# Another order of TensorE's turns and ScalarE's evictions in a pipelined linear transformer

## The diff under test

On TensorE, turn2 of chunk `two` goes ahead of the values of chunk `now`. On ScalarE, the exponential of q goes ahead of the eviction of the turned queries; the exponential of k goes ahead of the hT2 eviction; and raw(two, 2) goes from before the aT eviction to behind it. The work and the semaphores are the same.

```diff
--- before.py
+++ after.py
@@ -3081,10 +3081,10 @@
                     keys(now)
                 if three.exists:
                     down(three, 3)
+                if two.exists:
+                    turn2(two)
                 if now.exists:
                     values(now)
-                if two.exists:
-                    turn2(two)
                 if one.exists:
                     context(one)
                 if two.exists:
@@ -3151,24 +3151,22 @@
                     features(hT1[:], now.attn(5 * P, 2), s_turn1, s_hT1, now)
                 if one.exists:
                     turned(T_BANK, k_tok[:], s_k_turn, s_k_tok, one)
+                if now.exists:
+                    exponential(q, s_q_less, s_q_exp, now)
                 if one.exists:
                     turned(T_BANK, qT[:], s_q_turn, s_qT, one)
                 if now.exists:
-                    exponential(q, s_q_less, s_q_exp, now)
+                    exponential(k, s_k_less, s_k_exp, now)
                 if two.exists:
                     features(hT2[:], two.ffn(8 * P, 2), s_turn2, s_hT2, two)
-                if now.exists:
-                    exponential(k, s_k_less, s_k_exp, now)
-                if two.exists:
                     raw(two, 0)
                     raw(two, 1)
                 if now.exists:
                     values_out(now, one)
-                if two.exists:
-                    raw(two, 2)
                 if one.exists:
                     turned(C_BANK, aT[:], s_a, s_aT, one)
                 if two.exists:
+                    raw(two, 2)
                     raw(two, 3)
 
             steps(act, step, all_in(act))
```

## The computation

```python
def _linear_attn(q, k, v):
    q = jax.nn.softmax(q, axis=-1)          # over the 16 channels of a head
    k = jax.nn.softmax(k, axis=-2)          # over the 32 tokens of a batch row
    context = jnp.einsum('bhnd,bhne->bhde', k, v)
    return jnp.einsum('bhnd,bhde->bhne', q, context)
# in each of 6 layers
# x = x + linear_attn(heads of layernorm(x) @ wq, wk, wv) @ wo + bo
# x = x + leaky_relu(layernorm(x) @ w1, 0.01) @ w2       (w1: 128 -> 512)
```

## The kernel as it stood

| | |
|---|---|
| median of 3 runs | 4169.41 us (4165.31 to 4170.86) |
| profiled execution | 4170.86 us, its span 4169.1 us |
| busy over the span | PE 84%, VectorE 67%, ScalarE 58%, GpSimd 60% |
| this stage, its matmuls | about 566 to 1414 us |
| 600 to 1360 us, busy (760 us) | PE 723.78, VectorE 502.36, ScalarE 446.52, GpSimd 526.14 us |
| granted TensorE clock there | 1.00 |

### One profiled run, no edit

How to read it: one execution, slowest core, us unless ns; L and a number is a source line. 1 busy time by engine, 2 the same in 40 slices (tenths; PEclk the granted TensorE clock), 3 DMA queues, 4 the chain that set the end, 5 groups by cost and what they waited for, 6 DMA issues and landing times. The chain is left out here.

```text
span 4169.1 us, 119554 instructions
## 1 busy us (share of the span) xinstructions
PE 3506.7 (84%) x44673; PEld 2455.7 (59%) x44674; DVE 2783.9 (67%) x6958; ACT 2401.5 (58%) x5931; POOL 2497.3 (60%) x2841
## 2 busy tenths in 40 slices
PE   7999959999999669698598899978589999786766
PEld 5666637777677447465366666655356666453444
DVE  6888856666666423476445998876778888763655
ACT  6777735555555334286123777764567777543633
POOL 6666657767666553475424777655456666755733
PEclk9999979999999779898699999998689999887968
DMA  2111010000000122101121111110011111000023
GB/s 70 35 35 38 27 67 5 7 10 10 6 7 2 51 63 80 50 17 43 51 72 59 46 40 36 38 62 3 2 43 32 38 32 33 2 2 6 2 85 93
DMA packets 90544, 145.87 MB, mean 35 GB/s; under 512 B 10112, under 2 KB 66816, under 8 KB 89664
## 3 DMA queue, kind: packets, MB, share of 16 engines
q1 hardware_dynamic: 79936, 119.72, 8.9%
q0 software_dynamic: 10240, 20.99, 1.6%
HBM read 109.61 MB, written 31.06 MB: 34 GB/s over the span
## 5 line engine op out<-in xcount | busy, mean ns | idle before, releaser
L2230 POOL TENSOR_TENSOR t_cross_E<-t_cross_E,t_cross_inverse 128x1028 f32<-128x1028 f32 x128 | 243.4, 1902 | 164.0 <-DVE t_cross_inverse L2512 164.0
L2230 POOL TENSOR_TENSOR a_cross_E<-a_cross_E,a_cross_inverse 128x1028 f32<-128x1028 f32 x128 | 243.3, 1901 | 157.1 <-DVE a_cross_inverse L2512 157.1
L2230 POOL TENSOR_TENSOR e_cross_E<-e_cross_E,e_cross_inverse 128x1028 f32<-128x1028 f32 x128 | 243.6, 1903 | 137.1 <-DVE e_cross_inverse L2512 136.6
L3063 PE MATMUL l_psum<-l_ffn_w,l_hidden 128*128 128x128 f32 x1536 | 214.9, 284 | 3.0 <-POOL l_hidden L2936 3.0
L3063 PEld LDWEIGHTS l_psum<-l_ffn_w,l_hidden 128*128 128x128 f32 x1536 | 192.3, 193 | 29.9 <-issue 22.2
L3056 PE MATMUL l_psum<-l_hT,l_ffn_w 128*128 128x512 f32 x384 | 204.1, 634 | 0.9 <-ACT l_hT L3120 0.9
L2500 DVE TENSOR_REDUCE t_cross_negtop<-t_cross_psum 128x2 f32<-128x514 f32 x256 | 165.5, 688 | 48.9 <-PE t_cross_psum L2314 47.4
L2500 DVE TENSOR_REDUCE a_cross_negtop<-a_cross_psum 128x2 f32<-128x514 f32 x256 | 165.2, 687 | 40.9 <-PE a_cross_psum L2309 40.4
L2500 DVE TENSOR_REDUCE e_cross_negtop<-e_cross_psum 128x2 f32<-128x514 f32 x256 | 164.9, 685 | 36.5 <-PE e_cross_psum L2309 35.8
L2915 POOL TENSOR_SCALAR l_normed<-inner,l_moments,l_rstd 128x128 f32<-128x128 f32 x192 | 175.6, 924 | 14.8 <-POOL l_rstd L2909 14.8
L3219 DVE TENSOR_TENSOR inner<-l_psum,inner 128x512 f32<-128x512 f32 x48 | 33.2, 692 | 213.0 <-PE l_psum L3048 213.0
(11 more groups left out here) (757 smaller groups left out, 11855.6 us busy)
## 6 DMA issues: line engine op xcount, KB each, us to landing
a_cross_context<-context SPq DMA_DIRECT2D x32, 546.0 KB, 3.5
e_cross_context<-context SPq DMA_DIRECT2D x32, 546.0 KB, 3.5
t_cross_context<-context SPq DMA_DIRECT2D x32, 546.0 KB, 3.5
u_moe_weights<-pack_u_moe SPq DMA_DIRECT2D x1, 5633.0 KB
slots<-l_blank SPq DMA_DIRECT2D x6, 832.0 KB, 12.2
a_moe_x_slots<-slots SPq DMA_DIRECT2D x26, 192.0 KB
slots<-a_moe_y_slots SPq DMA_DIRECT2D x26, 192.0 KB
c_moe_x_slots<-slots SPq DMA_DIRECT2D x26, 192.0 KB
```

Of the source, the lines that this page charges most:

```text
L2230: pool.tensor_tensor(E[:, n % N], E[:, n % N], spread(inverse[:, n % 4], SK, 2), ALU.mult).then_inc(s_unit, 1)
L3063: last = pe.matmul(psum[:, D_BANK, t * P:(t + 1) * P], hidden[:, f, t * P:(t + 1) * P], c.ffn((NF + f) * P), start=(f == 0 and t == 0), st ...
```

## Expected

The bound was a cycle of VectorE up to the masked context and TensorE from the attend to the next queries; 0.5 + 0.8 = 1.3 us a step, times 47 = 60 us, gave 4229 us; predicted 4226 us, 4198 to 4250.

## Measured

Change in run time: +0.74%.

| | before | after |
|---|---|---|
| median | 4168.82 us (4 runs, 4165.31 to 4170.86) | 4198.39 us (4 runs, 4193.25 to 4206.71) |
| profiled execution, its span | 4170.86 us, 4169.1 us | 4199.95 us, 4198.1 us |
| granted clock, 600 to 1360 us | 1.00 | 1.00 |

The changed kernel is slower: ratio 1.0074, 95% interval 1.0056 to 1.0092, 29.6 us in the medians. The instruction counts are the same as well, so the time is longer waits or longer instructions somewhere.

What follows compares the result with a forecast made beforehand.

Steps and rivals of the forecast that it cites:

- What sets the cycle: In each chunk step: VectorE from the queries' end to the masked context, then TensorE from the attend to the next queries.
- Behind the attend, 0.8 us: The third up block's later copy and relu delay GpSimd's leaky addition, so TensorE's down matmuls start 0.8 us later each step.
- Ahead of the attend, 0.5 us: Exponential of k before hT2's eviction moves the up matmuls by 1.2 us, 0.7 us free: attend 0.5 us later.
- VectorE's stretch was held for fixed: Between the queries' end and the attend: VectorE's order is unchanged, and no change of its work's length was priced.
- the allowance for overlap counted twice: Over the whole kernel: if the terms counted some overlap twice, the time would be some 4195 us.
- The rival, 4137 us: Ahead of the attend, VectorE is spared the wait, at most 0.68 x 47 = 32 us; chance of faster 0.04.

## Afterwards

### Why the prediction was right in direction and twice too large in size

**The main cause.** The change makes the kernel slower by 29.6 us, in a stage of 48 chunk steps, for two reasons of about the same size. Moving the copy and relu of the third up block behind the aT eviction makes GpSimd's leaky addition, and the down matmuls with it, late: alone it cost 16.1 us (4182.87 us against 4166.74 us). The other three moves together cost 13.4 us (the changed kernel with that block put back took 4180.12 us). Their sum is 29.5 us. Of the second part, moving the exponential of k ahead of the hT2 eviction alone gave 13.4 us, so as far as the runs can tell it is the whole of it: hT2 (the second norm, turned), the up matmuls that read it and then the attend are late. turn2's place made no difference in the step (17.54 us with it put back, 17.56 us without).

**What sets the cycle: right.** The step was said to consist of VectorE's work from the end of the queries to the masked context, and TensorE's from the attend to the next queries. The single edits moved the step by what they changed in these two stretches. One thing is to be added: with the exponential of k moved, the attend waits no longer for the masked context but for TensorE's own up matmuls, so the first stretch then leads from VectorE's k through ScalarE's exponential and hT2 to them.

**Behind the attend, 0.8 us: the mechanism was right, the size nearly.** The forecast was that the moved block delays GpSimd's leaky addition, and with it the down matmuls that stand in TensorE's order ahead of the next queries. They stand 7.86 us behind the attend instead of 7.06 us, the 0.80 us forecast, with 0.64 us of listed waiting for GpSimd. At the next queries 0.65 us of it is left, as the turn of the keys follows the down matmuls by 1.00 us instead of 1.12 us and the queries follow that turn by 0.43 us instead of 0.47 us. So 0.15 us of this term did not come out.

**Ahead of the attend, 0.5 us: mis-sized.** The forecast was that the exponential of k holds up hT2, and that 1.2 us of delay less 0.7 us of free time come out at the attend. With that move alone, in the step that was read, the delay was 1.09 us and the free time 0.83 us, so 0.26 us; in the mean over 740 to 1355 us they were 0.99 and 0.75 us, nearly the same difference. The exponential of k started 4.18 us behind VectorE's first row, where 4.27 us was taken. And the two numbers of the forecast weren't of the same steps: the delay was worked out in one step, in which the free time was 0.83 us, and the 0.68 us was a mean over twelve steps, some of which had 0.65 us. The list of waits, too, shows 0.06 us less than there is from the time at which TensorE would have been ready (up's start and the 1.91 us that the up matmuls take ahead of the attend). Of a difference of two numbers of nearly the same size, errors of 0.1 us in each halved the result.

**The step that failed: VectorE's stretch was held for fixed.** The prediction priced the moved block by the wait that it makes and left VectorE's work ahead of the attend as it was. It isn't fixed. In the kernel before, GpSimd's bias addition ran from 956.19 to 957.47, and VectorE's first scaling, begun at 956.84, ended at 957.55: 0.71 us where the others took 0.33 us. When the down matmuls wait, the addition of the attention output and the second norm's moments don't, so GpSimd reaches its bias addition earlier, seen from the queries. In the changed kernel it ended at 969.28, ahead of the scalings at 969.31, and all four took 1.11 us instead of 1.48 us. The Trainium skill, in "SBUF — State Buffer", section "Who interferes with whom", has a rule for this: a VectorE tensor_scalar may run in a mode that needs the port pair it shares with GpSimd, and whichever of the two comes first holds it for its whole instruction while the other blocks. The trace agrees: in 35 of 36 steps of the kernel before, the first scaling ended 0.08 to 0.09 us behind GpSimd's addition, whether it took 0.52 or 0.95 us. Moving only the bias addition ahead, with TensorE's and ScalarE's orders of before, brought the mean scaling from 409 to 339 ns, the step from 16.96 to 16.65 us and the kernel from 4166.74 to 4154.83 us. That gain of 0.31 us is the one that the moved block gives back. With the block moved on top of the earlier bias addition, the kernel took 4185.31 us and the step 17.30 us: now the block costs 0.65 us over the 16.65 us, where it costs 0.34 us over the 16.96 us.

**The sum as measured.** 0.26 us for hT2, 0.65 us behind the attend, less 0.31 us on VectorE, is 0.60 us a step; times 47 that is 28 us, where 1.3 us and 60 us were forecast. The 0.70 us between the two are 0.24 us of the term of hT2, 0.15 us of the term behind the attend and 0.31 us that had no term. The two moves themselves do add up: 13.4 and 16.1 us alone, 29.6 us in the changed kernel. The 4226 us forecast as likeliest were 28 us too high. That 4198.39 us still lies in the range, at its low end of 4198 us, is luck: the allowance for overlap counted twice was a guess that named no overlap, and 1 us less would have missed it.

**The rival, 4137 us: wrong as a whole, right in one thing.** It said that the new order might spare VectorE the wait ahead of the attend. That wait did leave TensorE's list, but mostly because TensorE now arrives late; of the 0.68 us a step only 0.31 us came from VectorE, and the other terms were larger. VectorE's own order is unchanged, as the prediction said, yet its stretch became shorter.

### What to carry to other kernels

In a pipeline whose cycle passes from one engine to another, don't price a move by the wait that it makes alone; ask also what that delay does to the overlaps in the other stretch. Here a GpSimd operation that slid off a VectorE scaling gave back half of the cost, and once that overlap had been removed by other means the same move cost 0.65 us a step and not 0.34 us. Read the free time ahead of a wait from the moment at which the waiting engine would have been ready, and in the same step as the delay from which it is subtracted. And a new wait in the list, like turn2's 0.48 us, isn't a cost until removing it shortens the step.

### What the runs showed of the hardware

Where a GpSimd addition of 128 x 512 float32 was under way when a VectorE scaling of 128 x 128 float32 began, the scaling ended 0.08 to 0.09 us behind the addition, in each of the 35 such steps of the kernel before from 740 to 1355 us, and took 0.52 to 0.95 us instead of 0.34 us. Where only the last 0.05 to 0.22 us of the addition lay over the scaling, in six steps of the changed kernel, it kept its 0.34 us. Over a stage the scalings' mean fell from 409 to 339 ns when the addition was moved away, and 0.31 us of every 17 us step came back. The list of waits doesn't show it: it stands there only as a longer duration of one instruction out of four.
